# Attention: the queries are turned directly behind the new rows of K, ahead of the fourth product with values

## What was changed

In TensorE's turn, `turn_queries` moves from behind the fourth product with values, `times_values(3)`, to directly behind `turn_new_keys`. No instruction and no wait of any engine is added, removed or altered; two neighbours on TensorE trade places in every turn that has both.

```diff
                     times_values(2)
                 if begins:
                     turn_new_keys()
+                    turn_queries()
                 if ends:
                     times_values(3)
-                if begins:
-                    turn_queries()
-                if ends:
                     times_values(4)
                 if works:
                     turn_probs(n, p, 0)
```

## The program it belongs to

```python
q = einsum('bsd,ed->bse', x, Wq)     # likewise k, v
q, k = rope(rmsnorm(q, q_norm_w), pos), rope(rmsnorm(k, k_norm_w), pos)
k_all = concatenate([k_cache[block_table], k], axis=1)   # 512 + 128 keys
v_all = concatenate([v_cache[block_table], v], axis=1)
scores = where(valid, einsum('bqhd,bkhd->bhqk', q, k_all) / sqrt(128), -1e30)
o = einsum('bhqk,bkhd->bqhd', softmax(scores), v_all)
x = x + einsum('bse,de->bsd', o, Wo)
```

## The kernel as it stood

| | before |
|---|---|
| median of 3 runs | 1269.32 us (1268.02 to 1269.87) |
| the profiled execution: its time, its span | 1268.86 us, 1266.7 us |
| mean granted TensorE clock | 0.991 |
| PE busy | 1200.2 us (95%) |
| VectorE (DVE) busy | 983.8 us (78%) |
| GpSimd (POOL) busy | 841.8 us (66%) |
| ScalarE (ACT) busy | 796.4 us (63%) |

### Profiler output for the unedited kernel

The page is one execution under the profiler, slowest core; times in us unless marked ns, Lnnn a source line. Parts: engine busy times, 40 slices in busy tenths (PEclk is TensorE's granted clock), DMA queues, the critical chain, the costliest instruction groups (busy, mean ns, idle before and its releaser), DMA issues. The chain is left out here.

```text
span 1266.7 us, 30623 instructions
## 1 busy us (share of the span) xinstructions
PE 1200.2 (95%) x6872; PEld 1035.7 (82%) x6872; DVE 983.8 (78%) x2200; ACT 796.4 (63%) x1648; POOL 841.8 (66%) x1257
## 2 busy tenths in 40 slices
PE   2777899999999999999999999999999999999978
PEld 0566688888888888888888888888888888888757
DVE  6772688888888888888888888888888888888633
ACT  5544566666666666666666666666666666666544
POOL 2242777777777777777777777777777777777511
PEclk9988999999999999999999999999999999999999
DMA  5212333223333332333333223333332233332045
GB/s 174 76 55 59 81 85 77 74 79 84 85 85 84 84 82 67 83 84 84 84 85 84 70 75 84 84 85 84 85 84 68 79 83 85 84 84 55 1 148 192
DMA packets 234854, 106.60 MB, mean 84 GB/s; under 512 B 152657, under 2 KB 218450, under 8 KB 234706
## 3 DMA queue, kind: packets, MB, share of 16 engines
q1 hardware_dynamic: 233680, 106.20, 32.2%
q10 hardware_dynamic: 1154, 0.18, 0.1%
HBM read 104.20 MB, written 35.65 MB: 110 GB/s over the span
## 5 line engine op out<-in xcount | busy, mean ns | idle before, releaser
L342 ACT ACTIVATE prob<-scores,bias,q_inv 128x640 f32<-128x640 f32 x256 | 227.1, 887 | 297.9 <-DVE bias L437 297.9
L411 DVE TENSOR_TENSOR ptL<-turned,ptH 128x512 fp32r<-128x512 f32 x320 | 220.7, 690 | 104.4 <-ACT ptH L335 101.5
L431 DVE CUSTOM_DVE_ANT_0 scores<-scores,late 128x640 f32<-128x640 f32 x256 | 211.9, 828 | 42.7 <-PE scores L61 33.7
L259 POOL TENSOR_SCALAR prob<-prob,den_inv 128x640 f32<-128x640 f32 x256 | 206.2, 806 | 15.0 <-DVE den_inv L442 12.2
L335 ACT CAST ptH<-turned 128x512 fp32r<-128x512 f32 x320 | 179.3, 582 | 25.5 <-PE turned L537 25.5
L537 PE MATMUL turned<-ident,prob 128*128 128x128 f32 x1280 | 192.0, 272 | 0.0
L537 PEld LDWEIGHTS turned<-ident,prob 128*128 128x128 f32 x1280 | 159.9, 141 | 27.2 <-DVE ptL L411 0.6
L61 PE MATMUL p_q<-wH,xH 128*128 (+1 forms) x512 | 178.0, 348 | 2.8 <-DVE xL L411 2.3
L61 PE MATMUL scores<-kH,qH 128*128 128x320 f32 x512 | 170.8, 334 | 3.7 <-ACT prob L342 2.6
L61 PE MATMUL p_q<-wH,xL 128*128 (+1 forms) x512 | 173.0, 338 | 0.0
L61 PE MATMUL p_q<-wL,xH 128*128 (+1 forms) x512 | 172.7, 337 | 0.0
(11 more groups left out here) (211 smaller groups left out, 2888.3 us busy)
## 6 DMA issues: line engine op xcount, KB each, us to landing
gathered<-in_kv_cache SPq DMA_DIRECT2D x1024, 32.0 KB, 2.1
wr<-in_wall SPq DMA_DIRECT2D x64, 320.0 KB, 3.3
k_raw<-gathered SPq DMA_DIRECT2D x64, 256.0 KB, 3.6
v_raw<-gathered SPq DMA_DIRECT2D x64, 256.0 KB, 4.1
raw_mask<-in_mask SPq DMA_DIRECT2D x8, 1024.0 KB, 5.6
xTs<-in_xT SPq DMA_DIRECT2D x2, 1024.0 KB, 11.1
out<-y SPq DMA_DIRECT2D x8, 256.0 KB, 2.1
r_raw<-in_wall SPq DMA_DIRECT2D x5, 320.0 KB, 3.1
```

Source lines behind the costliest of these rows:

```text
L259: done = Gp.tensor_scalar(prob[p][:, h, :], prob[p][:, h, :], den_inv[p][:, h:h + 1], 1.0, ALU.mult, ALU.mult)
L342: A.activation(prob[p][:, h, :].rearrange("p (a k) -> p a k", a=2), scores[h % 2][:, :, 0:HALF], ACT.Exp, bias=bias[p][:, h:h + 1], scale= ...
L411: return V.tensor_tensor(o, full, high.bitcast(FP32), ALU.subtract)
L431: V.tensor_tensor_reduce(out=s, in0=s, in1=late[:, :, :], scale=1.0, scalar=LOWEST, op0=ALU.subtract, op1=ALU.max, accum_out=row_max[:, h: ...
```

## Measured

Run time went up by 2.2%.

| | before | after |
|---|---|---|
| median, in the comparison of 4 runs each | 1269.59 us | 1296.9 us (1295.41 to 1297.55) |
| ratio, with its 95% interval | | 1.0217 (1.0204 to 1.023): slower |
| span of the profiled execution | 1266.7 us | 1295.4 us |
| mean granted TensorE clock | 0.991 | 0.988 |

The forecast was 1298 us, slower. The change costs 27.3 us.

What follows compares the result with a forecast made beforehand. TensorE was taken to bound the attention. Turns losing 0.59 and 0.47 us alternate, 0.53 us on average, at most 33 us over 62 turns, taken as 29 us: 1298 us, range 1285 to 1308.

Steps and rivals of the forecast that it cites:

- the queries are ready no sooner: Ahead of TensorE's turning of the queries: GpSimd's sum ends at 610.88, the turning begins at 611.06, 0.18 us later.
- the length of the product: On TensorE at the turning of the queries: idle for about 0.78 us in place of the moved product with values.
- the 0.18 us between the sum's end and the turning: Between GpSimd's sum and TensorE's turning of the queries: 0.18 us, assumed the same in the next turn (627.66 to 627.84).
- the 0.19 us ahead of the first score: TensorE's idle time while qL is being made: 0.19 us a turn, which the moved product now covers.
- the loss is not won back a turn later: VectorE's chain to the rotated queries waits for TensorE's scores (0.17 us) and ScalarE's rounding (0.82 us), so the sum moves too.
- the sum of the terms: Delay of the first score: +0.59 and +0.47 us in alternating turns, 0.53 us on average, 33 us at most over 62 turns.
- GpSimd's rough spans: GpSimd's sum in the trace: if it ends 0.1 us sooner than shown, the loss is 6 us less.
- The strongest way to the other side: Sum ready well before its modelled end, turning early, 0.19 us saved each turn: 12 us less, 1257 us; faster: chance 0.03.

## Review

### Why the prediction was right

The forecast was 1298 us with a range of 1285 to 1308 us, slower with a chance of 0.94. Measured was 1296.9 us, against 1269.59 us before.

The main cause: TensorE works in the order in which its instructions are written, and the queries moved to a place that it reaches before GpSimd has added their two halves. It waits there in every turn, 0.62 us more than before, while the product that stood there comes after. Of this 0.19 us is won back in another place, which leaves about 0.44 us a turn. Two kernels show the cause. With the sum over half of the heads, 0.73 us instead of 1.29 us long and all else in the program as in the changed kernel, the time was 1265.87 us, 31 us less than the changed kernel. With the sum left out it was 1265.57 us, and 1265.96 us with the sum left out in the old order: once nothing waits for the sum, the order costs nothing.

- That the queries are ready no sooner, as their sum ended 0.18 us before TensorE turned them: right. In the changed kernel the turning starts 0.14 us behind the sum's end in one turn and 0.12 us in the next.
- That TensorE loses the length of the product, 0.78 us and 0.66 us in the two alternating turns (0.72 us on average): right in kind, 0.10 us too large. The trace shows 0.76 us of idle time of the weight load instead of 0.14 us. The forecast took the 0.18 us between the sum's end and the turning as a delay that stays. It was no delay but TensorE's own order; once TensorE really waits, 0.14 and 0.12 us pass. Nor is that a fixed number: with the queries turned between the second and the third TensorE product of the fourth block it was 0.06 us. Why these differ stays open.
- That the 0.19 us ahead of the first score is won, since the moved product hides the rounding of the queries: right. It was 0.19 us a turn and is gone.
- That the loss is not won back a turn later, as VectorE's chain to the queries hangs on TensorE's scores: right. From the first to the last turning of queries it took 1094.1 us instead of 1066.3 us, 27.8 us for 63 turns. GpSimd's sum starts as far ahead of the turning of the new rows of K as before (0.69 us against 0.68 us in one turn, 0.78 us both times in the next), so it is late with TensorE in every turn.
- That the sum of the terms, 0.53 us a turn or 33 us, be lowered to 29 us for GpSimd's rough spans: it came out near the 27.3 us measured, but the reason was only half right, so the nearness is in part luck. Counted from the turning of the new rows of K, the queries were turned 0.08 us and 0.18 us sooner than before in the two turns, where the forecast had nothing and 0.12 us. That the loss is 0.44 us a turn and not 0.53 us comes from the shorter delay behind the sum more than from an earlier sum (which ended 0.63 us behind the start of the turning of K before and 0.59 us after, in one of the two turns, and 0.51 us both times in the other).
- The strongest way to the other side was that the queries are ready early, the turning starts early and the whole 0.19 us is won in each turn (1257 us). The queries were not ready early. With the sum left out, so that they were, the new order's median was 1265.57 us and the old order's 1265.96 us, 0.4 us apart; the traces of one execution each show 5.0 us over the attention. The new order wins the 0.19 us and pays 0.10 us of it back as a wait ahead of the product of queries and keys for the fourth head: VectorE's bias for the second head, 0.43 us instead of 0.22 us long beside a GpSimd instruction, delays the exponential of that head, whose bank the fourth product needs.

A place a little ahead of the old one costs nothing. With the queries between the second and the third TensorE product of the fourth block, 0.24 us ahead of their old place, the whole computation took 1266.84 us beside 1268.49 us before (ratio 0.9984, 0.9974 to 0.9995).

### What to carry to other kernels

An instruction that is moved forward in the order of the busiest engine gains only if its operands are ready by the time the engine reaches the new place; look up when the slowest of them ends, for each turn of the loop, and put other work there if that is later. If the chain that makes the operand is itself fed by the busy engine, the wait comes back in every turn. The gap between a producer's end and the consumer's start is a delay only where the consumer had been idle before it; otherwise it is just the queue, and in a sum it should be counted from a pair that truly waits.

### What the runs showed of the hardware

VectorE's subtraction kL = k_raw - kH, both from SBUF, took a median of 1152 ns before and 682 ns where GpSimd's normalising of the last head no longer fell upon its start. The view of the tile kL over 305 to 1005 us, of the kernel before and of the one with the sum over two heads:

```profile
L411 DVE TENSOR_TENSOR kL<-k_raw,kH x42: 1090/1152/1227, 306.4 to 1000.0; 128x512 fp32r<-128x512 f32 x42
```

```profile
L411 DVE TENSOR_TENSOR kL<-k_raw,kH x42: 681/682/682, 304.7 to 991.5; 128x512 fp32r<-128x512 f32 x42
```

In the changed kernel such a subtraction runs from 640.80 to 641.90 beside a normalising from 640.56 to 641.36, and takes 1.10 us. The Trainium skill, "SBUF — State Buffer", section "SBUF: two separate sides", says that a VectorE operation with two SBUF inputs and a GpSimd operation that reads SBUF share one pair of ports, which the first to start holds for its whole instruction while the other waits. The traces agree in kind: of the normalising 0.56 us were still to run when the subtraction started, and the subtraction took 0.42 us more than its 0.68 us, 0.14 us less than that rest.

VectorE's small bias instruction, of row_max and q_inv, does the same. It takes 0.16 us alone. With the sum left out in the new order, one started at 626.49, beside GpSimd's k_u that ran from 626.44 to 626.90, and took 0.43 us: 0.27 us more, with 0.41 us of k_u still to run. The two cases repeat in every turn from 305 to 1005 us: in the kernel before, the subtraction took longer by the rest of the normalising less 0.13 to 0.15 us, and in the new order without the sum the second bias took longer by the rest of k_u less 0.14 to 0.15 us. A bias that started only 0.04 us behind a GpSimd instruction kept its 0.16 us (628.76, beside k_rot from 628.72 to 629.09). The trace shows it as a longer row and not as idle time, and it can lie on the way to TensorE, as it does ahead of the fourth head's product of queries and keys. What the longer subtraction costs the kernel was not measured by itself: with the sum left out in the old order it takes 682 ns, and the kernel took 1265.96 us beside 1268.49 us.
